# Attention inputs in two token ranges, a folded norm affine, and a third bank for row minima

### Which function is being tuned?

```python
x = x + _L0_attn_ref(_layernorm(x), ...)      # gated delta rule, chunks of 64 tokens
x = x + _L0_ffn_ref(_layernorm(x), ...)       # 15 experts, 3 per token, and a shared one
x = x + _L1_attn_ref(_layernorm(x), ...)      # the first attention
x = x + _L1_ffn_ref(_layernorm(x), ...)       # the nested attention

def _L1_attn_ref(X_embed, Wq, bq, Wk, bk, Wv, bv, Wo, bo):   # 16 heads of width 8
    Q, K, V = X_embed @ Wq + bq, X_embed @ Wk + bk, X_embed @ Wv + bv
    Q = Q.reshape(N, heads, L, dh)            # a plain reshape: head h holds 32 whole tokens
    ...
    A = jax.nn.softmax(einsum('neax,nebx->neab', Q * scale, K * scale), axis=2)
    return einsum('neab,neax->neax', A, V).reshape(N, L, H) @ Wo + bo

def _L1_ffn_ref(x, router_prob, norm_w, norm_b, ...):         # 8 heads of width 16
    for e in range(4):                        # 128 tokens each, with m = 128 >> e channels
        xn = _layernorm(xe, norm_w, norm_b)[..., :m]
        q, k, v = xn @ q_w[:, :m].T + q_b, ...
    attn = softmax(q @ k.T * d ** -0.5)       # over all 512 tokens
    ...                                       # projection with o_w[:m, :m], residual
```

### Which lines change?

For the first attention tokens 0 to 127 are normalized, projected, split, stored and read apart from tokens 128 to 511. The copies of one part into its places become one DMA with a repeated source. The nested reads go in four pieces of two heads each. In the nested norm the weight is multiplied in together with the scale, the bias enters through matmuls of a repeated bias column that open the accumulation of the projections, and the signal that the scale is ready comes after four of the eight transposing matmuls. The nested minima use three banks and a new order. An activation with Sqrt stands ahead of each of the later three norms.

```diff
-Q_PARTS, K_PARTS = (0, 0, 1, 0, 1, 2), (0, 1, 0, 2, 1, 0)
+Q_PARTS, K_PARTS = (0, 0, 0, 1, 1, 2), (1, 0, 2, 0, 1, 0)
+Q_PLACES, K_PLACES = (slice(0, 3), slice(3, 5), slice(5, 6)), (slice(1, 6, 2), slice(0, 5, 4), slice(2, 3))
...
+NEG_BANK = (2, 3, 6)
+FIRST = 128
...
+            tok = (slice(0, FIRST), slice(FIRST, S))[h]
+            eng.dma_start(head_d[h][t, :, :].rearrange("(i r) z -> r i z", i=6)[:, (Q_PLACES, K_PLACES)[t][part], :],
+                          (qsp, ksp)[t][part][:, tok].unsqueeze(1).broadcast_to([128, 3 - part, tok.stop - tok.start])
+                          ).then_inc(a_wr[h][3 * t + part].sem, 16)
...
+            for k in range(4):
+                eng.dma_start((QHrow, KHrow)[t][0:96, 1024 * k:1024 * k + 1024],
+                              nest_d[t, :, :].rearrange("(x g) z -> x (g z)", g=8)[:, 1024 * k:1024 * k + 1024]
+                              ).then_inc(b_heads[k].sem, 16)
...
 # sync
-                attn_store(sp, b, 1, 0)
-                attn_store(sp, b, 0, 0)
-                attn_store(sp, b, 1, 1)
-                attn_reads(sp, b, 0)
+                attn_store(sp, b, 0, 1, 0)
+                attn_store(sp, b, 0, 0, 0)
+                attn_store(sp, b, 0, 1, 1)
+                attn_store(sp, b, 1, 1, 0)
+                attn_store(sp, b, 1, 0, 0)
+                attn_reads(sp, b, 0, 0)
+                attn_store(sp, b, 1, 1, 1)
+                attn_reads(sp, b, 1, 0)
...
 # tensor, first attention
                 layer_norm(b, 2)
+                pe.wait_ge(xn_first.sem, xn_first.at(b, 1))
+                for k, name in enumerate(("wk", "wq")):
+                    pe.matmul(ps[2 + 4 * k][:, 0:FIRST], w(name), xn[:, 0:FIRST], start=True, stop=True).then_inc(a_mm.sem, 1)
                 pe.wait_ge(ln_dve.sem, ln_dve.at(b, 6))
-                for k, name in enumerate(("wk", "wq", "wv")):
-                    pe.matmul(ps[2 + k][:, :], w(name), xn[:, :], start=True, stop=True).then_inc(a_mm.sem, 1)
+                for k, name in enumerate(("wk", "wq")):
+                    pe.matmul(ps[3 + 4 * k][:, 0:S - FIRST], w(name), xn[:, FIRST:S], start=True, stop=True).then_inc(a_mm.sem, 1)
+                pe.matmul(ps[4][:, :], w("wv"), xn[:, :], start=True, stop=True).then_inc(a_mm.sem, 1)
                 keep_warm(12)
                 pe.wait_ge(a_in[0][0].sem, a_in[0][0].at(b, 16))
...
-                    if p == NP // 2:
+                    if p == FIRST // 16:
                         pe.wait_ge(a_in[0][1].sem, a_in[0][1].at(b, 16))
...
 # tensor, nested attention
-                layer_norm(b, 3)
+                mean(b, 3)
+                for e in range(NX):
+                    m = D >> e
+                    for k, name in enumerate(("kw", "qw")):
+                        pe.matmul(ps[2 + k][:, 128 * e:128 * e + 128], w(name, p1=m),
+                                  w("nb", p1=m).broadcast_to([m, 128]), start=(e == 0), stop=False)
+                    pe.matmul(ps[4][:, 128 * e:128 * e + 128], w("nb", p1=m).broadcast_to([m, 128]),
+                              w("vw", p1=m), start=(e == 0), stop=False)
+                variance(b, 3)
+                keep_warm(1)
+                spread_scale(b, 3)
...
                 keep_warm(10)
...
-                pe.wait_ge(b_dma.sem, b_dma.at(b, 2 * 16))
...
                 def negated(i):
-                    if i >= 2:
-                        pe.wait_ge(b_m.sem, b_m.at(b, i - 1))
-                    pe.matmul(ps[2 + i % 2][:, :], QH[0:96, h, 128 * q:128 * q + 128], KH[0:96, h, :],
+                    if i % 8 == 0:
+                        pe.wait_ge(b_heads[i // 8].sem, b_heads[i // 8].at(b, 32))
+                    if i >= 3:
+                        pe.wait_ge(b_m.sem, b_m.at(b, i - 2))
+                    pe.matmul(ps[NEG_BANK[i % 3]][:, :], QH[0:96, h, 128 * q:128 * q + 128], KH[0:96, h, :],
...
-                for i in range(16):
+                for i in range(19):
                     negated(i)
-                negated(16)
                 turn(0)
-                negated(17)
+                for i in range(19, 23):
+                    negated(i)
                 pe.wait_ge(b_rdma.sem, b_rdma.at(b, 32))
...
-                    if i < 7:
-                        negated(18 + 2 * i)
-                    if i < 7:
-                        negated(19 + 2 * i)
-                    if i == 8:
+                    if i < 5:
+                        negated(23 + 2 * i)
+                    if i < 4:
+                        negated(24 + 2 * i)
+                    if i == 5:
                         turn(1)
...
 # scalar
             def layer_norm(b, i):
+                sc.activation(warm[:, :], w("lneps"), ACT.Sqrt)
                 squares(b, i)
...
-                casts(b, a_dve, a_cast)
-                attn_store(sc, b, 0, 1)
-                attn_store(sc, b, 1, 2)
-                attn_store(sc, b, 0, 2)
+                casts(b, 0, slice(0, FIRST), a_dve, a_cast)
+                attn_store(sc, b, 0, 0, 1)
+                attn_store(sc, b, 0, 1, 2)
+                attn_store(sc, b, 0, 0, 2)
+                casts(b, 1, slice(FIRST, S), a_dve, a_cast)
+                attn_reads(sc, b, 0, 1)
...
 # vector
-                ve.tensor_tensor(xn[:, :], xc[:, :], ps[LN_BANK + 1][:, :], ALU.mult).then_inc(ln_dve.sem, 1)
-                ve.wait_ge(ln_dve.sem, ln_dve.at(b, 9))
-                ve.tensor_scalar(xn[:, :], xn[:, :], w("nw"), w("nb"), ALU.mult, ALU.add).then_inc(b_xn.sem, 1)
+                ve.scalar_tensor_tensor(xn[:, :], xc[:, :], w("nw"), ps[LN_BANK + 1][:, :], ALU.mult, ALU.mult).then_inc(b_xn.sem, 1)
```

More of the change, by code:

```diff
@@ L107, in build @@
         sd = sb("sd", [128, 2, 4])
+        warm = sb("warm", [128, 1])
         u = sb("u", [128, S])
@@ L128, in build @@
         combB = A[:, 8192:8192 + E * S].rearrange("a (j t) -> a j t", j=E)
-        QXrow, KXrow = (A[:, o:o + 2048].bitcast(BF16) for o in (8192, 10240))
-        QX, KX = (t.rearrange("a (g t) -> a g t", g=16) for t in (QXrow, KXrow))
+        QXrow, KXrow = ([A[x, o:o + 8 * z].bitcast(BF16) for x, o, z in places] for places in
+                        (((slice(0, 48), 8192, FIRST), (slice(64, 112), 8192, S - FIRST)),
+                         ((slice(0, 48), 8192 + 8 * FIRST, FIRST), (slice(64, 112), 8192 + 8 * (S - FIRST), S - FIRST))))
+        QX, KX = ([r.rearrange("a (g t) -> a g t", g=16) for r in t] for t in (QXrow, KXrow))
         QHrow, KHrow = (A[:, o:o + 2048].bitcast(BF16) for o in (12288, 14336))
@@ L256, in build @@
         cb_d = nc.dram_tensor("comb_scratch", [E, S], F32, kind="Internal").ap()
-        head_d = nc.dram_tensor("heads_scratch", [2, 2, 6 * 128, S // 2], BF16, kind="Internal").ap()
+        head_d = [nc.dram_tensor(f"heads_scratch{h}", [2, 6 * 128, z], BF16, kind="Internal").ap()
+                  for h, z in enumerate((FIRST, S - FIRST))]
         nest_d = nc.dram_tensor("nested_scratch", [2, 6 * 128, S], BF16, kind="Internal").ap()
@@ L317, in build @@
         f2_mm = Signal("fc2_mm", NE)
[L319 to L322, removed]
+        a_mm, a_dve, a_act = Signal("attn_proj_mm", 5), Signal("attn_split", 12), Signal("attn_v", 1)
+        a_cast, b_cast = Signal("attn_cast", 8), Signal("b_cast", 4)
+        a_wr = [[Signal(f"a_part{i}_stored{h}", 16) for i in range(6)] for h in range(2)]
+        xn_first = Signal("attn_xn_first", 1)
+        b_wr = [Signal(f"b_part{i}_stored", 16) for i in range(6)]
         a_in = [[Signal(f"attn_spread_{l}{h}", 16) for h in range(2)] for l in "qk"]
@@ L331, in build @@
         b_mm, b_dve, b_pool, b_v = Signal("b_proj_mm", 3), Signal("b_split", 6), Signal("b_vpad", 3), Signal("b_v_ready", 4)
-        b_dma = Signal("b_spread", 2 * 16)
+        b_heads = [Signal(f"b_heads{k}_spread", 2 * 16) for k in range(4)]
         b_s, b_m = Signal("b_scores", 32), Signal("b_min", 32)
@@ L340, in build, with attn_store @@
         block = ctx.enter_context(nc.Block())
-        def attn_store(eng, b, t, part):
+        def attn_store(eng, b, h, t, part):
             if part < 2:
-                eng.wait_ge(a_cast.sem, a_cast.at(b, 2 * part + 2 - t))
+                eng.wait_ge(a_cast.sem, a_cast.at(b, 4 * h + 2 * part + 2 - t))
             else:
[L347 to L351, removed]
+                eng.wait_ge(a_dve.sem, a_dve.at(b, 6 * h + 6 - t))
+            tok = (slice(0, FIRST), slice(FIRST, S))[h]
+            eng.dma_start(head_d[h][t, :, :].rearrange("(i r) z -> r i z", i=6)[:, (Q_PLACES, K_PLACES)[t][part], :],
+                          (qsp, ksp)[t][part][:, tok].unsqueeze(1).broadcast_to([128, 3 - part, tok.stop - tok.start])
+                          ).then_inc(a_wr[h][3 * t + part].sem, 16)
         def nested_store(eng, b, t, part):
@@ L358, in nested_store, with attn_reads @@
                 eng.wait_ge(b_dve.sem, b_dve.at(b, 6 - t))
[L359 to L363, removed]
```

(77 more changed lines are left out.)

10 lines of the change are left out of this document (4 added, 6 removed).

### What does the profiler show before the change?

One profiled execution on the slowest core, in us unless ns is written; L12 is line 12 of the kernel. 1 busy time (PEld: TensorE's weight loads), 2 busy tenths in 40 slices (PEclk: granted clock), 3 DMA queues, 4 the chain that ended last, 5 costly groups with the idle time before them and its releaser, 6 DMA issues.

```text
span 3266.5 us, 91164 instructions
## 1 busy us (share of the span) xinstructions
PE 2725.6 (83%) x39796; PEld 1432.6 (44%) x39796; DVE 1828.1 (56%) x3413; ACT 1427.1 (44%) x3099; POOL 647.8 (20%) x700
## 2 busy tenths in 40 slices
PE   3478888898878988789887888878988798887887
PEld 1365324742256412664136632365324652256412
DVE  4445665466654666537655366545675456654364
ACT  1244454435444364344734436334454335444262
POOL 0121221312112211212213122121221212112210
PEclk8699988998899988989979999799898999899997
DMA  3211222012220123201331022211222012220111
GB/s 101 62 22 50 44 72 55 15 49 48 76 50 13 49 50 77 55 5 53 66 84 30 13 78 70 54 22 50 42 75 55 15 50 48 75 47 14 49 43 42
DMA packets 243101, 161.00 MB, mean 49 GB/s; under 512 B 178440, under 2 KB 223752, under 8 KB 234256
## 3 DMA queue, kind: packets, MB, share of 16 engines
q1 hardware_dynamic: 226704, 134.19, 16.4%
q10 hardware_dynamic: 16000, 20.98, 2.8%
HBM read 107.85 MB, written 47.50 MB: 48 GB/s over the span
## 4 chain that ended last, share of the span: by engine, by line
PE 67%; DVE 17%; DMA 5%; issue 5%; ACT 3%; SPq 2%; POOL 0%; ACTq 0%; DVEq 0%
PE bank L973 7%; PE bank L679 6%; PE bank L1035 4%; PE bank L961 4%; PE bank L698 4%; PE bank L907 4%; PE bank L571 4%; PE bank L898 3%; PE bank L899 3%; PE bank L635 3%; PE bank L1014 3%; PE bank L1049 2%; PE bank L694 2%; PE bank L665 2%; DMA arenaA<-heads_scratch 2%
## 5 line engine op out<-in xcount | busy, mean ns | idle before, releaser
L1293 ACT ACTIVATE arenaB<-bank,arenaB 128x512 f32<-128x512 f32 x512 | 346.9, 685 | 137.2 <-DVE arenaB L1714 130.7
L1714 DVE TENSOR_REDUCE arenaB<-bank 128x2 f32<-128x1024 f32 x256 | 311.4, 1222 | 152.9 <-PE bank L961 152.9
L1500 DVE TENSOR_TENSOR arenaB<-bank,W 128x256 f32<-128x256 f32 x384 | 159.8, 422 | 341.3 <-PE bank L679 335.6
L679 PE MATMUL bank<-arenaB 64*64 64x64 f32 x6144 | 250.0, 235 | 68.1 <-DVE arenaA L1544 51.2
L1445 DVE SCALAR_TENSOR_TENSOR arenaA<-bank,W,arenaA 128x511 f32<-128x511 f32 (+2 forms) x384 | 286.3, 747 | 22.6 <-ACT arenaA L1130 4.4
L973 PE MATMUL bank<-arenaB 128*1 128x512 f32 x1024 | 271.4, 624 | 22.3 <-DVE arenaB L1719 22.3
L698 PE MATMUL bank<-arenaB 64*64 64x64 f32 x6144 | 247.3, 233 | 33.2 <-DVE arenaB L1500 16.2
L1901 POOL TENSOR_TENSOR arenaB<-arenaB,arenaA 128x512 f32<-128x512 f32 x120 | 152.0, 1272 | 617.5 <-DMA arenaA<-comb_scratch 376.5
L571 PE MATMUL bank<-W 128*128 128x512 f32 x548 | 273.8, 639 | 0.0
L1143 ACT ACTIVATE arenaB<-bank 128x256 f32<-128x256 f32 x384 | 146.8, 385 | 270.7 <-PE bank L698 222.2
L679 PEld LDWEIGHTS bank<-arenaB 64*64 64x64 f32 x6144 | 223.6, 148 | 92.2 <-DVE arenaA L1544 59.0
(11 more groups left out here) (234 smaller groups left out, 5037.9 us busy)
## 6 DMA issues: line engine op xcount, KB each, us to landing
arenaA<-comb_scratch SPq DMA_DIRECT2D x24, 1280.0 KB, 9.2
l_scratch<-arenaB SPq DMA_DIRECT2D x32, 512.0 KB, 2.6
arenaB<-gamma_scratch SPq DMA_DIRECT2D x16, 640.0 KB, 7.9
arenaB<-eg_scratch SPq DMA_DIRECT2D x32, 256.0 KB, 10.0
A<-l_scratch SPq DMA_DIRECT2D x512, 4.0 KB, 1.7
arenaB<-x_scratch SPq DMA_DIRECT2D x512, 4.0 KB
arenaA<-eg_scratch SPq DMA_DIRECT2D x16, 512.0 KB, 7.5
heads_scratch<-arenaB SPq DMA_DIRECT2D x64, 128.0 KB, 2.0
```

What stands on the lines that cost most here:

```text
L679: mm = pe.matmul(cell(bank, res_half(e, g), q), L[c][s, q, :], T[s, q, :], start=True, stop=True)
L1293: ex = sc.activation(Ering[i % 8], ps[PAIR_BANK[p % 3] + t][:, :], ACT.Exp, bias=mcol[:, i % 8:i % 8 + 1], scale=-1.0, accum_out=zcol[:, i ...
L1500: ve.tensor_tensor(Wm[:, 4 * g:4 * g + 4, :], group(bank, g).rearrange("a (q t) -> a q t", q=4), mask, ALU.mult).then_inc(w_ev.sem, 1)
L1714: ve.tensor_reduce(mcol[:, 2 * (p % 4):2 * (p % 4) + 2], both(bank), AX, ALU.min).then_inc(a_m.sem, 1)
```

### How long did it take before?

| what | before |
|---|---|
| time, median of 3 runs | 3280.2 us (3275.74 to 3281.2) |
| the profiled execution: its time / its span | 3268.35 us / 3266.5 us |
| PE, VectorE (DVE), ScalarE (ACT) busy | 2725.6 us (83%), 1828.1 us (56%), 1427.1 us (44%) |
| GpSimd (POOL) busy | 647.8 us (20%) |
| mean granted TensorE clock | 0.907 |
| the chain that ended last, by engine | PE 67%, DVE 17%, DMA 5%, issue 5%, ACT 3% |
| one batch, layer norm of the first attention to first scores | 1539.97 to 1565.69 us |
| the same batch, first attention to first nested matmul | 1565.69 to 1654.17 us |

### Faster or slower?

New time over old: 0.9701, so faster.

The changed kernel takes 3177.9 us (median of four runs, 3170.7 to 3191.3) against 3278.0 us before in the same session. The ratio is 0.9701, with a 95% interval of 0.967 to 0.9733, by which it is some 98 us less; 3204 us was predicted, within 3165 to 3245 us. The profiled execution of after spans 3173.7 us, 92.8 us less than before.

The account below looks back on a forecast made before the run. Round trips through HBM were taken to set the chain, with PE idle or on matmuls nobody reads. 6.2 + 2.8 + 1.1 + 2 - 3.1 + 0.5 = 9.5 us a batch, 76 us over eight: 3204 us, within 3165 to 3245 us.

Parts of the forecast that it names:

- The first attention: Before the first attention's scores: first range's read lands near 1557 us, the unchanged filler becomes the limit; 6.2 us a batch.
- the later tokens come in time: First attention: later tokens are wanted eight pairs on, some 12 us later, which should cover their read.
- Minima at 0.69 us each, so a third bank gives nothing: Nested attention: VectorE limits the minima at 0.69 us each, 12.44 us for 18; a third bank alone gains nothing.
- four more minima fill the time in which the row of minima travels by way of HBM: Nested attention: four more minima fill VectorE's 3.15 us idle while the row travels; 2.8 us a batch gained.
- The nested reads: Nested attention: smaller reads come in time for the 10.76 us filler, which limits again; 1.1 us idle behind it goes.
- The norm: Nested norm: one VectorE pass and half the transposing matmuls leave, about 2 us gained; 24 bias matmuls lose 3.1 us.
- Sqrt ahead of the norms: Later three norms: a Sqrt ahead gives perhaps 0.2 us each, 0.5 us a batch.

### Why was the prediction right in its size and wrong in one mechanism?

The main causes of the 98 us are two. Running the first 128 tokens ahead is worth about 39 us: with one token range put back, the stretch from the first attention's norm to its scores rose from 152.3 to 191.5 us over eight batches, of the 202.8 us before, and the ratio to the kernel before went from 0.970 to 0.989 (some 62 us, with the scatter of stretches that the range does not touch in it). The third bank for the nested minima is worth about 30 us: with two banks the stretches from the filler to the end of PV took 479.9 and 483.7 us (old and new order), and in four kernels with three banks 451.7 to 452.7 us, whatever else was altered; the ratios were 0.983 with two banks and 0.970 and 0.974 with three (new and old order).

- *The first attention: the first tokens' read lands before the filler ends, so the filler becomes the limit, 6.2 us a batch.* Right. Each batch gained 6.3 us on average, 5.9 us of idle time before the scores and 0.4 us ahead of the filler. The idle time is gone in all eight, and in the fourth batch the first read has landed 2.6 us ahead, 16.5 us after the norm began, where 17.0 us was expected. Its stores, which were to go out about five microseconds sooner, did so 2.3 us (the first) to 4.0 us (the last) sooner, and its reads 5.2 us sooner. That the later tokens come in time held too: PE's scores show no wait for them.
- *Minima at 0.69 us each, so a third bank gives nothing; four more minima fill the time in which the row of minima travels by way of HBM, 2.8 us a batch.* This step failed, and the failure was hidden by a size that came out near. The 0.69 us was read as VectorE's own pace because the groups looked full. It was the mean of two paces of a loop over two banks, in which the next matmul waits for a minimum to end: 0.60 us while TensorE is granted 2.4 GHz, and 0.70 to 0.71 us at 1.2 GHz, where a minimum then waits for its matmul. With three banks minima start every 0.60 us at either level (13.85 us for 23). The new order, which the prediction paid 2.8 us for, gave nothing: with two banks it took 483.7 us against 479.9 us for the old, with three 452.0 us against 452.7 us. It empties the travel time but leaves PE's work behind it as long.
- *What the bank gives lies mostly behind the minima.* Not foreseen at all. The scores and PV took 278.2, 276.6 and 270.2 us with two banks and 252.5 to 257.4 us with three, whether 9 or 14 minima stand in them. PE is recorded as busy in nearly all of it, and its granted clock is 0.81 to 0.85 with two banks against 0.89 to 0.94 in three of the four kernels with three. In the fourth batch of the kernel with three banks and the old order PE enters the stretch at 1.2 GHz (granted 0.50) and has 2.4 GHz (granted 1.00) and transposed scores of 0.38 instead of 0.63 us within 4.6 us; with two banks and the new order it still has 1.2 GHz after 7.1 us. Over all batches 2.4 GHz is back after 3.5 to 6.6 us in 28 of 32 with three banks and after 10 to 13 us in all 24 with two. That the bank brings the clock back sooner is shown by these. Why is open: with two banks PE's matmuls start 0.46 us apart here, waiting for minima, instead of 0.42 us, but in four batches of the kernel with three banks and the bias on VectorE the clock came back as late as with two (0.80 to 0.85 over the stretch) although the matmuls started 0.42 us apart. The Trainium skill, page "TensorE: Matmul & The Clock Gate", section "A second HAM failure mode: psum-queue depth-cycling", tells of matmuls cycling through PSUM banks that leave PE short idle times and of a clock that swings between its levels; these traces show both, the waits (0.46 against 0.42 us) and the swing (granted 0.50, 1.00, 0.50 and 1.00 within one batch of the changed kernel), and not that the one makes the other.
- *The nested reads: they come in time and the filler limits, 1.1 us a batch.* Right in kind. The idle time behind the filler fell by 12.7 us over eight batches (1.6 us each); 1.14 us was one batch's value, below the average. The filler itself shrank by another 3 us, which is scatter: with the same code it took 76 to 89 us over eight batches in the other variants, by the clock that it got.
- *The norm: 2 us gained by a VectorE pass and half of the transposing matmuls, 3.1 us lost to bias matmuls.* Right that it loses, high in both terms. Between mean and variance stand 4.12 us instead of 2.70 us, 1.4 us lost; from the variance to the projections it is 5.6 us instead of 6.0 us on average, 0.4 us gained, and with the bias and the second pass back on VectorE it was 4.4 us, so the pass saved is not what counts there. Norm and projections together grew by 4.1 us over eight batches. With the bias back on VectorE alone they took 100.6 us, against 109.9 to 117.6 us in five kernels that keep the bias matmuls, so this piece costs some 9 to 17 us in the trace; in the time it does not show beyond the intervals.
- *Sqrt ahead of the norms, about 0.2 us each.* Right where it was looked at: in the first attention's norm the scale is ready 4.02 us after the mean instead of 4.19 us, in all eight batches.

The forecast of 76 us fell short of 98 us because the bank's effect through the clock and a larger idle time behind the filler were left out. Another 7.7 us came from the delta rule stretch, whose instructions the change leaves alone and which lay between 5.5 us above and 6.8 us below the kernel before in the five other variants, so it is hardly the change's.

### What carries over to other kernels?

When two engines hand two buffers to and fro, the spacing of either one can be the loop's and not that engine's, and it can change inside one group when TensorE's clock does (0.60 and 0.70 us here): compare it with a stretch where the engine finds its work ready before calling it the limit. When PE is slowed ahead of a PE-bound stretch, look at the granted clock at that stretch's start; here a spare bank paid more there than where it was used. Work meant to cover a transfer becomes the next limit once the transfer is shortened, and its length then sets the gain.

### What was not expected of the hardware?

A VectorE minimum over 128x512 is recorded as 0.683 us long, yet in the changed kernel the next starts 0.60 us after it, at either level of TensorE's clock, so a duration is not the spacing of a full engine. The Trainium skill, page "VectorE: DVE Perf Modes", section "The DRAIN you can't avoid", says that an instruction does not start until the one before has emptied, and that one which is not held starts earlier; the 0.60 us against 0.683 us here agrees with the second.

A small store took long to land while large reads were under way. In the changed kernel's chain, fourth batch (start us, us, what), the store of the next batch's gates, 32 KB, is issued 0.36 us after a read of the later tokens on the same queue and takes 12.89 us; the gate loads and the row sums follow it on SyncE's queue:

```profile
1524.86 12.89 DMA gamma_by_half<-u
...
1547.59 7.97 DMA rowsum_scratch<-arenaB
1555.58 3.65 DMA arenaB<-rowsum_scratch
```

The timeline shows PE idle for 2.05 us behind it:

```profile
1559.68 1.03 PE L991 MATMUL bank<-arenaB 128*1 128x512 f32 x4 [2.05 <-DVE arenaB L1773]
```

The store's median is 11.7 us over the eight batches and was 14.9 us before the change, against 1.8 us for the 32 KB stores of the first tokens on ScalarE's queue; the read just ahead of it landed 0.2 us before it, but that the reads hold it up was not tried. Waits of VectorE for the row sums were 14.5 us in sum before and 17.2 us after, so this wait is hardly new, and with one token range the attention loops were no shorter.
